# First aggregate's high halves moved between the score weights and the wide product of an attention layer, with the first loads reordered

### What is the reference?

```
h    = relu(layernorm(x))
hw   = h @ W_sa                                  # "wide product"
s    = (hw @ a_left)[:, None] + (hw @ a_right)[None, :]
e    = where(adj != 0, exp(-leaky_relu(s, 0.01)), 0)
x_a  = (e / (e.sum(1) + 1e-5)) @ hw
agg  = adj @ h                                   # "aggregate"
x_b  = agg @ W_gcnb + b_gcnb
g_a  = sigmoid([agg, h] @ Wa.T + ba)             # one number for each node
g_b  = sigmoid([agg, h] @ Wb.T + bb)
out  = x + sigmoid(g_a * x_a + g_b * x_b)
```

### What does the change do?

SyncE asks for x tiles 4 and 5 only after tiles 2 and 3 have landed, and for tiles 6 and 7 only after the wide weights have landed. GpSimd asks for `adj` piece 0 without waiting for x tile 0. ScalarE makes the first `nat_hi` (the high halves of tiles 0 and 1) before it normalises tiles 2 and 3. VectorE takes the second turned tile's low half before it splits the score weights. On TensorE the four matmuls of `b_pair(0)` that use high halves run before the first wide product and the four with low halves stay behind it; two 512-column warm-up matmuls are added ahead of the score weights and two of 128 columns between their halves, and the seven of 128 columns behind them are gone.

```diff
--- before.py
+++ after.py
@@ -237,8 +237,9 @@
             load_x(2)
             sp.dma_start(wa_sb[:, :, :], w_wide).then_inc(wa_landed, 16)
             sp.dma_start(c_sb[:, :], consts).then_inc(c_landed, 16)
+            sp.wait_ge(x_landed[2], 16)
             load_x(3)
-            sp.wait_ge(x_landed[2], 16)
+            sp.wait_ge(wa_landed, 16)
             load_x(4)
             sp.wait_ge(x_landed[3], 16)
             load_x(5)
@@ -295,7 +296,6 @@
             pool.wait_ge(ident_ready, 2)
             pool.affine_select(out=ident[:, :], in_=ident[:, :], compare_op=ALU.not_equal, fill=1.0,
                                base=0, pattern=[[-1, P]], channel_multiplier=1).then_inc(ident_ready, 1)
-            pool.wait_ge(x_landed[0], 16)
             load_adj(0)
             norms(0)
             norms(1)
@@ -415,8 +415,8 @@
             h0_tiles(1)
             h0t_highs(0)
             h0t_highs(1)
+            nat_highs(0)
             h0_tiles(2)
-            nat_highs(0)
             nat_highs(1)
             h0t_highs(2)
             mv_highs(0)
@@ -639,8 +639,8 @@
             moments(2)
             w_wide()
             h0t_lows(0)
+            h0t_lows(1)
             w_scores()
-            h0t_lows(1)
             nat_lows(0)
             moments(3)
             narrow_results(0)
@@ -770,13 +770,12 @@
                 if j == NT - 1 and h == 1:
                     ins.then_inc(b_done, 1)
 
-            def b_pair(p):
-                for h in range(2):
-                    pe.wait_ge((nat_high, nat_ready)[h], p + 1)
-                    for j in range(2 * p, 2 * p + 2):
-                        if h == 0:
-                            pe.wait_ge(adj_landed[piece_of(0, j)], 16)
-                        b_half(0, j, h)
+            def b_pair(p, h):
+                pe.wait_ge((nat_high, nat_ready)[h], p + 1)
+                for j in range(2 * p, 2 * p + 2):
+                    if h == 0:
+                        pe.wait_ge(adj_landed[piece_of(0, j)], 16)
+                    b_half(0, j, h)
 
             def b_products(c, j0, j1):
                 if j0 == 0 and c == 1:
@@ -863,19 +862,23 @@
             turn(0)
             warm(1)
             turn(1)
+            warm(2)
             pe.wait_ge(c_landed, 16)
             for k in range(KT):
                 for m in range(KT):
                     ins = pe.matmul(wl_bank[:, k, :], wt_sb[:, m, k * P:(k + 1) * P],
                                     c_sb[:, C_AVEC + 2 * m:C_AVEC + 2 * m + 2], start=(m == 0), stop=(m == KT - 1))
+                if k < KT - 1:
+                    warm(2, P)
             ins.then_inc(wl_product, 1)
-            warm(7, P)
+            b_pair(0, 0)
             wide(0)
             wide(1)
             turn(2)
-            b_pair(0)
+            b_pair(0, 1)
             for p in range(1, NPAIR):
-                b_pair(p)
+                b_pair(p, 0)
+                b_pair(p, 1)
                 if p + 1 < NPAIR:
                     turn(p + 2)
                 wide(p + 1)
```

### What did one profiled run look like?

How to read it: one execution, slowest core, us unless ns; L and a number is a source line. 1 busy time by engine, 2 the same in 40 slices (tenths; PEclk the granted TensorE clock), 3 DMA queues, 4 the chain that set the end, 5 groups by cost and what they waited for, 6 DMA issues and landing times.

```text
span 176.4 us, 3398 instructions
## 1 busy us (share of the span) xinstructions
PE 171.5 (97%) x1325; PEld 125.7 (71%) x1325; DVE 146.8 (83%) x309; ACT 115.7 (66%) x169; POOL 18.5 (11%) x42
## 2 busy tenths in 40 slices
PE   7899999999999999999999999999999999999992
PEld 2466776654444468888844488888888888888892
DVE  3889997748999999799999922999999999976551
ACT  3679899642899988748494640775875884863310
POOL 3745436030000200000000000000000000000000
PEclk9999999999999999999999999999999999999999
DMA  5999996999990598000001100000010010011101
GB/s 134 291 253 268 209 188 108 215 202 220 294 426 33 85 212 178 0 4 2 0 4 59 59 0 4 0 0 0 4 59 0 6 59 0 4 61 59 61 32 30
DMA packets 5519, 16.87 MB, mean 96 GB/s; under 512 B 624, under 2 KB 1408, under 8 KB 4736
## 3 DMA queue, kind: packets, MB, share of 16 engines
q0 software_dynamic: 1584, 8.39, 24.7%
q1 hardware_dynamic: 3920, 8.27, 13.3%
HBM read 22.94 MB, written 2.11 MB: 142 GB/s over the span
## 4 chain that ended last, share of the span: by engine, by line
PE 94%; DMA 2%; SPq 1%; DVE 0%; issue 0%; ACT 0%; DVEq 0%
PE ps L768 31%; PE ps L811 16%; PE ps L810 16%; PE ps L809 16%; PE ps L757 6%; PE ps L802 6%; DMA c_sb<-in_consts 2%; PE ps L744 2%; SPq L233 1%; PE ps L869 1%; SPq L238 0%; PE ps L851 0%; DVE logit L723 0%; ACT logit L410 0%; DVE res L630 0%
## 5 line engine op out<-in xcount | busy, mean ns | idle before, releaser
L809 PE MATMUL ps<-mv_lo,e_hi 128*128 128x257 f16 (+2 forms) x272 | 71.0, 267 | 0.0
L811 PE MATMUL ps<-mv_hi,e_lo 128*128 128x257 f16 (+2 forms) x272 | 70.9, 266 | 0.0
L810 PE MATMUL ps<-mv_hi,e_hi 128*128 128x257 f16 (+2 forms) x272 | 70.8, 266 | 0.0
L376 ACT ACTIVATE z<-z,log_e 128x1024 f32<-128x1024 f32 x32 | 36.8, 1149 | 29.0 <-DVE z L567 29.0
L567 DVE SCALAR_TENSOR_TENSOR z<-sl_row,exs,far 128x512 f32<-128x512 f32 x64 | 45.1, 747 | 0.0
L575 DVE TENSOR_TENSOR e_lo<-z,e_hi 128x1024 f16<-128x1024 f32 x32 | 39.0, 1220 | 1.2 <-ACT e_hi L386 1.2
L768 PE MATMUL ps<-adj,nat_lo 128*128 128x512 f16 x128 | 36.8, 379 | 0.0
L768 PE MATMUL ps<-adj,nat_hi 128*128 128x512 f16 x128 | 36.8, 379 | 0.0
L386 ACT ACTIVATE e_hi<-z 128x1024 f16<-128x1024 f32 x32 | 33.3, 1042 | 0.0
L810 PEld LDWEIGHTS ps<-mv_hi,e_hi 128*128 128x128 f16 x272 | 26.5, 98 | 3.2
L809 PEld LDWEIGHTS ps<-mv_lo,e_hi 128*128 128x128 f16 x272 | 26.4, 97 | 3.3
(11 more groups left out here) (69 smaller groups left out, 170.1 us busy)
## 6 DMA issues: line engine op xcount, KB each, us to landing
adj<-in_adj_t POOLq DMA_DIRECT2D x6, 1024.0 KB, 10.0
x_sb<-in_x SPq DMA_DIRECT2D x6, 512.0 KB, 8.6
out<-res SPq DMA_DIRECT2D x7, 256.0 KB, 2.0
adj<-in_adj_t POOLq DMA_DIRECT2D x3, 512.0 KB, 7.9
x_sb<-in_x SPq DMA_DIRECT2D x3, 256.0 KB, 4.3
sl_row<-sl_line SPq DMA_DIRECT2D x1, 768.0 KB, 8.9
adj<-in_adj_t POOLq DMA_DIRECT2D x2, 256.0 KB, 5.3
wa_sb<-in_w_wide SPq DMA_DIRECT2D x1, 258.0 KB, 3.9
```

The costliest lines, as they stand in the source:

```text
L376: act.activation(z[:, n % ZRING, :, :], z[:, n % ZRING, :, :], ACT.Exp, bias=log_e[:, 0:1], scale=SLOPE - 1.0).then_inc(exp_done, 1)
L809: pe.matmul(ps[:, bank, cols], e_hi[:, s, i1], mv_lo[:, j, cols], start=(j == 0), stop=False)
L810: pe.matmul(ps[:, bank, cols], e_hi[:, s, i1], mv_hi[:, j, cols], start=False, stop=False)
L811: return pe.matmul(ps[:, bank, cols], e_lo[:, s, i1], mv_hi[:, j, cols], start=False, stop=(j == NT - 1))
```

### How long did it take before?

| What | Value |
|---|---|
| Median of 3 executions | 178.86 us (177.87 to 180.51) |
| The profiled execution | 178.25 us, span 176.4 us |
| PE (TensorE) busy | 171.5 us, 97% of the span |
| DVE (VectorE) busy | 146.8 us, 83% |
| ACT (ScalarE) busy | 115.7 us, 66% |
| Granted TensorE clock | 1.00 in every stretch (2.4 GHz) |
| Chain that ended last, by engine | PE 94%, DMA 2%, all else 1% or less |
| x tile 0: asked for, first read by DVE | 0.72 us, 3.13 us |
| `adj` piece 0 (256 KB): asked for | 3.40 us |
| TensorE's waits, whole span | 1.2 us at the start (zeros), 0.3 us for the first h tile |

### What did the forecast say?

TensorE was taken to bound the kernel (94% of the chain that ended last). 0.7 us lost and 0.87 us saved gave about -0.2 us, with loads only widening it by -0.5 to +0.5: 178.6 us, range 177.4 to 179.9.

### What happened to the run time?

The kernel now needs 0.55% more time.

| | Before | After |
|---|---|---|
| Median, 22 executions each | 178.93 us (177.87 to 180.51) | 180.42 us (178.59 to 183.29) |
| Ratio after / before | | 1.0055, 95% interval 1.0028 to 1.0082 |
| The profiled execution: time, span | 178.25 us, 176.4 us | 180.11 us, 178.3 us |
| PE busy | 171.5 us | 172.1 us |
| Chain that ended last | PE 94%, DMA 2% | PE 87%, DMA 7%, DVE 3% |

The changed kernel is slower, by 0.55% in the compared executions.

A forecast was written before the change was run, and what follows sets the result against it.

The forecast's parts named there:

- the one on loads: Opening loads: x tiles 0 and 1 may land 0.1 to 0.4 us later, c_sb is relieved; -0.5 to +0.5 us.
- strongest way to the other side: Opening: early adj piece delays x and c_sb, or tiles 4 and 5 late; TensorE stands 2 to 3 us; 181.5 us.
- The forecast for the order of the work: TensorE's opening: first wide product starts 0.7 us later, 0.87 us is saved behind it, net about -0.2 us.
- The slack of tiles 4 and 5: x tiles asked for some 2 us later, normalised at 12.77 us, turned at 13.83 us: slack under half a microsecond.

### Why was the prediction wrong?

The forecast was 178.6 us, hardly a change; the changed kernel takes 180.42 us, against 178.93 before.

**The main cause of the outcome is the first `adj` piece asked for at once.** Put into the kernel before by itself, it made it slower by 1.17% (1.0077 to 1.0156); taken out of the changed kernel, it left 1.0007 (0.9981 to 1.0033), no loss. What it does is seen in `c_sb`, which carries the score weights' operands and was what TensorE waited for already. Its time from request to landing over eight kernels: 4.4, 4.1 and 4.4 us where the `adj` piece waits for x tile 0, and 5.6, 5.9, 5.8, 5.8 and 5.8 us where it does not. In the changed kernel the score weights so start at 8.18 us instead of 7.01.

**The step that failed** is the one on loads: that `c_sb` would be relieved because x tiles 4 and 5 are asked for later, and that the price of the early piece would fall on x tiles 0 and 1. Neither happened: `c_sb` took 1.2 us longer (5.6 us instead of 4.4), and x tile 0 was read at 2.93 us, not later than before (3.13 us). And the x request that was put off had stood behind `c_sb` in SyncE's own order, so it had taken nothing from it: with the old x order in its place `c_sb` took 4.1 us, with the new one 4.4. The `adj` request comes from another engine and does not stand behind `c_sb`: its 256 KB, asked for at 1.67 us instead of 3.40, moved at the same time as the 516 KB of `wa_sb` and `c_sb`. From 4 to 6 us of the span SyncE's queue moved 0.61 MB before and 0.22 MB after, and GpSimd's moved 0.22 MB where it had moved nothing. The Trainium skill, "DMA: Bandwidth & Descriptors", section "Queues, rings and completion order", says that each DMA engine takes turns between the queues that have work for it, packet by packet, and that it takes the descriptors of one queue in their order. By that rule a piece in GpSimd's queue shares the engines with SyncE's loads at once, while one behind them in the same queue has to wait; the eight landing times agree, and so do the packets from 4 to 6 us, 111 of GpSimd's and 116 of SyncE's. About equal packets were not equal time: GpSimd's took 67% of the engines' time in that stretch and SyncE's 33%, and both together moved less (0.44 MB) than SyncE's alone had.

**The forecast named this danger** as its strongest way to the other side, a late x or `c_sb` that lets TensorE stand for 2 to 3 us (it stood 1.07) and 181.5 us in all, but gave it no chance of its own: 181.5 us is still within 2% of the kernel before, so its 0.04 for slower by over 2% does not cover it. The mechanism was there. The sum added nothing for the loads and gave them -0.5 to +0.5 us of range, and did not set the 1.7 us by which the request moved against the loads in flight at that moment.

**The clock was not in the forecast at all.** Where TensorE stands for `c_sb`, its clock can fall later. In the kernel before with only the load orders changed, it stood 1.75 us, and from 11 to 14 us the granted clock was 0.50, 1.2 GHz. In the changed kernel the two added warm-ups shorten that wait to 1.07 us in the profiled execution, where the clock stayed at 1.00; but 8 of its 22 executions had means of 0.990 or 0.981 and took 181.1 to 183.3 us, while the median of the 14 others is 179.8 us. With seven warm-ups instead of two the mean was 0.998 or more in 12 of 12 executions and the longest took 180.67 us. So the outcome has two parts: about 0.9 us at the median of the executions at full clock, for the late loads (179.8 - 178.93; 179.35 - 178.41 with seven warm-ups), and 1.3 to 3.4 us more (181.1 or 183.2 - 179.8) in about a third of all executions for the clock. The Trainium skill, "TensorE: Matmul & The Clock Gate", section "Part 1: The HAM clock gate", says that the array runs at half or full rate by how busy it has been; the stretches at 0.50 behind a wait, and their absence when zeros fill it, agree.

**The forecast for the order of the work was about right.** It was a net of -0.2 us: 0.87 us of high halves out of the later stretch, against a first wide product that starts 0.7 us later. With the load orders as before and only the order of work changed, the ratio was 1.0006 (0.9988 to 1.0024), -0.2 to +0.4 us, and in the profiled execution the later work started 0.28 us later. In the profiled execution of the changed kernel with only the `adj` request back behind x tile 0, it started 0.25 us earlier (10.99 against 11.24), which is the forecast's gain, but no average shows it. The forecast had not seen a wait: without the early request, the high halves stand 0.37 us for the `adj` piece. That wait is what the early request removes, at the price of 1.2 us on `c_sb`. That the two new warm-ups of 512 columns and the wait take back what the filled gap gives is argued from these traces; no run left either out alone.

**The later x tiles** are settled only in part. The slack of tiles 4 and 5, which the forecast doubted, held. Tiles 6 and 7, asked for only after the wide weights, were late: VectorE waited 1.93 us for them and TensorE 0.8 us behind it, and 1.3 us of the profiled execution's 1.9 us went there. With the `adj` request back behind x tile 0 the wide weights landed sooner, tiles 6 and 7 were asked for at 6.4 us instead of 7.7, VectorE did not wait for them, and the ratio was 1.0007 (though in its profiled execution, a long one of 180.66 us, VectorE waited 3.10 us for tiles 8 to 11). So without the early piece the late x order costs nothing that shows on average; it costs in company with the early piece, which makes `wa_sb` land later and so the request for tiles 6 and 7. How much is open. With the early piece and the old x order the ratio was 1.0040 (1.0006 to 1.0074), against 1.0055 for both, and the intervals overlap. At full clock its eight executions have a median of 178.77 us against 178.63 before, 0.14 us, where the changed kernel loses 0.9. That points to the late x tiles, and not to `c_sb`, for much of the 0.9 us; but eight executions, from 178.57 to 180.12 us, do not settle it, and in its one profiled execution the later work was late by 0.88 us.

### What carries over to other kernels?

A load that is moved forward can take its time from the loads in flight at that moment, as it did here; look at which of them somebody waits for, and whether the moved one stands in the same engine's order (here it then waited behind them) or in another's (here it then shared at once). Look too at what waits for a load that somebody else waits for: here the request for x tiles 6 and 7 waited for the delayed `wa_sb`. A wait of TensorE costs itself and, as two traces here show about 2.5 us after work resumed, perhaps its clock: read the granted clock in short stretches behind the wait and its mean in every execution, since one profiled execution can miss it. Work on zeros that filled the wait kept the clock here (12 of 12 executions) but did not bring the wait back.

### What did the hardware show that was not expected?

The clock does not fall during the wait but after work has resumed: in the kernel before with only the `adj` request early, TensorE stood until 8.38 us, ran at full rate to about 10.8 us (1.00 in the stretch 9 to 10, 0.89 in 10 to 11), and then had 0.50 from 11 to 14 us while it was busy in every one of those stretches. A wait of 1.37 us ahead of the score weights, with the x order put back in the changed kernel, left the clock at 1.00 in the profiled execution, and four of that kernel's 12 executions still had means of 0.991 or less. And 256 KB in another queue, asked for 1.5 to 1.7 us sooner, delayed a load of 258 KB by 1.2 to 1.8 us in the three pairs of kernels that differ in nothing else (4.4 to 5.6, 4.4 to 5.8 and 4.1 to 5.9 us from request to landing). From 4 to 6 us in the changed kernel both queues moved about as many packets (111 and 116) and bytes (0.22 MB each), but GpSimd's took twice the engines' time of SyncE's (67% against 33%).
